# Local softmax: the row maximum is subtracted on TensorE inside PSUM instead of on VectorE

**Profiler page.** One profiled execution on the slowest core, in us unless ns is written; L12 is line 12 of the kernel. 1 busy time (PEld: TensorE's weight loads), 2 busy tenths in 40 slices (PEclk: granted clock), 3 DMA queues, 4 the chain that ended last, 5 costly groups with the idle time before them and its releaser, 6 DMA issues. The chain is left out here.

```text
span 609.9 us, 14218 instructions; the slowest of 8 cores (589.4 to 609.9 us)
## 1 busy us (share of the span) xinstructions
PE 534.8 (88%) x5088; PEld 392.4 (64%) x5088; DVE 479.4 (79%) x1085; ACT 416.1 (68%) x795; POOL 286.9 (47%) x232
## 2 busy tenths in 40 slices
PE   0569599999999559999999997899999999999984
PEld 0245256556665337877788775677887777887773
DVE  5747276667662879999999878999999999898852
ACT  1752365555556157888889878687898888898773
POOL 9345130000000686647776438767665777544610
PEclk9986688888888679999999999999999999999997
DMA  4059730000000032232432530353222622141220
GB/s 116 0 123 174 246 112 1 1 2 1 2 1 0 1 94 67 64 92 71 105 77 77 146 89 2 105 147 102 72 71 71 178 71 70 44 123 49 72 71 9
DMA packets 24148, 44.47 MB, mean 73 GB/s; under 512 B 4752, under 2 KB 9248, under 8 KB 23696
## 3 DMA queue, kind: packets, MB, share of 16 engines
q1 hardware_dynamic: 22672, 41.89, 25.6%
q0 software_dynamic: 688, 1.41, 1.7%
q10 hardware_dynamic: 720, 0.26, 0.2%
HBM read 19.30 MB, written 0.13 MB: 32 GB/s over the span
## 5 line engine op out<-in xcount | busy, mean ns | idle before, releaser
L793 POOL TENSOR_TENSOR rotn<-rot,rnorm 128x512 f32<-128x512 f32 x82 | 84.8, 1044 | 82.1 <-ACT rnorm L1019 70.3
L467 DVE TENSOR_REDUCE part<-ps_ring 128x1 f32<-128x512 f32 x128 | 81.9, 685 | 31.9 <-PE ps_ring L548 31.2
L518 ACT ACTIVATE prob<-ps_exp 128x1024 f32<-128x1024 f32 x64 | 65.4, 1024 | 44.5 <-PE ps_exp L567 44.3
L776 POOL TENSOR_TENSOR tab<-rope_sb,scales 128x256 f32<-128x256 f32 x21 | 19.5, 927 | 118.0 <-POOLq L388 111.7
L789 POOL TENSOR_TENSOR rot<-rot 128x512 f32<-128x512 f32 x42 | 53.5, 1275 | 43.0 <-DVE rot L859 43.0
L548 PE MATMUL ps_ring<-ks,qs 128*128 128x512 f32 x128 | 55.4, 524 | 3.3 <-DMA ks<-w_lo 2.7
L991 ACT ACTIVATE kT<-turns 64x512 f32<-64x512 f32 x84 | 49.5, 589 | 9.7 <-PE turns L1098 8.6
L577 PE MATMUL ps_o<-prob,vs 128*32 128x256 f32 x512 | 47.7, 450 | 7.7 <-ACT prob L518 7.7
L1098 PE MATMUL turns<-ident,rotn 128*128 128x128 f32 x328 | 47.6, 278 | 6.1 <-POOL rotn L793 3.6
L1109 PE MATMUL qvp<-w_hi,x_hi 128*128 128x512 f32 x82 | 40.4, 493 | 13.3 <-issue 7.0
L784 POOL TENSOR_TENSOR rot<-rot 128x512 f32<-128x512 f32 x40 | 50.1, 1274 | 0.0
(11 more groups left out here) (159 smaller groups left out, 1310.2 us busy)
## 6 DMA issues: line engine op xcount, KB each, us to landing
vwin<-vtile SPq DMA_DIRECT2D x120, 128.0 KB, 2.4
w_raw<-in_lqkv SPq DMA_DIRECT2D x18, 512.0 KB, 4.5
vwin<-vtile SPq DMA_DIRECT2D x80, 64.0 KB, 2.0
wo_sb<-in_lwo SPq DMA_DIRECT2D x6, 512.0 KB, 7.3
w_sb<-in_lw SPq DMA_DIRECT2D x6, 384.0 KB, 8.0
ks<-w_hi SPq DMA_DIRECT2D x8, 256.0 KB, 4.6
w_sb<-in_lw SPq DMA_DIRECT2D x6, 192.0 KB, 8.0
xin<-in_x_all SPq DMA_DIRECT2D x4, 256.0 KB, 7.5
```

Of the source, the lines that this page charges most:

```text
L467: dve.tensor_reduce(part[:, h % 2, t, c + k:c + k + 1], ps_ring[:, n % RING, :], AX.X, ALU.max).then_inc(v_ring, 1)
L518: act.activation(prob[:, w % PSLOTS], ps_exp[:, w % 2], ACT.Exp, scale=GD ** -0.5).then_inc(a_exp, 1)
L793: pool.tensor_tensor(rotn[:, part, HEADS[h]], rot[:, part, HEADS[h]], rnorm[:, part, HEADS[h]].unsqueeze(2).broadcast_to([P, PAIRS, HD]), ...
```

**Starting point.**

- time before, median of 3 runs: 598.77 us (598.5 to 602.96)
- the profiled execution: time of its slowest core: span 609.9 us (cores from 589.4 to 609.9)
- busy, slowest core: PE / DVE / ACT / POOL: 534.8 / 479.4 / 416.1 / 286.9 us
- busy in the 100 us from 400 to 500: PE / DVE / ACT / POOL: 97.70 / 94.31 / 83.08 / 66.93 us

**Computes.**

```python
sim = jnp.einsum('bhwie,bhwje->bhwij', bq, bk2) * QK_SCALE
sim = jnp.where(mask, -jnp.finfo(sim.dtype).max, sim)
attn = jax.nn.softmax(sim, -1)
out = jnp.einsum('bhwij,bhwje->bhwie', attn, bv2)
...
for i in range(DEPTH):
    x = attn_layer(shift_tokens(x), Wqkv[i], q_scale[i], k_scale[i], Wo[i]) + x
    x = ffn_layer(shift_tokens(x), ln_g[i], ln_b[i], W1[i], b1[i], W2[i], b2[i]) + x
```

**Change tried.** The row maximum is written negated, as fp32r, to `less`. TensorE adds it to the scores in PSUM by a matmul of an identity with `less` broadcast over the 64 keys of each head, one for each half. ACT's exponential then reads PSUM and writes `prob`. VectorE's subtraction, which read PSUM and wrote `prob`, is gone. The key projection of the next tile, which waited for the subtraction to have read the bank, now waits for the exponential.

```diff
-        mx = sb("mx", [P, NH])
+        less = sb("less", [P, NH], F32R)
+        ident_m = sb("ident_m", [P, P], F32R)
...
             def maxima(n, h):
                 dve.wait_ge(p_s[h], at(n))
-                dve.tensor_reduce(mx[:, HEADS[h]], ks[:, h, :].rearrange("p (h k) -> p h k", k=KEYS), AX.X,
-                                  ALU.max).then_inc(v_max[h], 1)
-
-            def less_max(n, h):
-                dve.wait_ge(v_max[h], at(n))
-                need(dve, p_pt[h], at(n - 1))
-                dve.tensor_tensor(prob[:, HEADS[h]], ks[:, h, :].rearrange("p (h k) -> p h k", k=KEYS),
-                                  mx[:, HEADS[h]].unsqueeze(2).broadcast_to([P, PAIRS, KEYS]),
-                                  ALU.subtract).then_inc(v_sub[h], 1)
+                need(dve, p_less[h], at(n - 1))
+                dve.tensor_reduce(less[:, HEADS[h]], ks[:, h, :].rearrange("p (h k) -> p h k", k=KEYS), AX.X,
+                                  ALU.max, negate=True).then_inc(v_max[h], 1)
...
-                 (maxima, 0, 1, at), (clamp_q, None, 0, at), (less_max, 0, 1, at), (maxima, 1, 1, at),
-                 (less_max, 1, 1, at), (denominators, 0, 1, at), (scale_y, None, 2, fed), (sum_k, 0, 0, kv),
+                 (maxima, 0, 1, at), (clamp_q, None, 0, at), (maxima, 1, 1, at), (denominators, 0, 1, at), (scale_y, None, 2, fed), (sum_k, 0, 0, kv),
...
             def exponentials(n, h):
-                act.wait_ge(v_sub[h], at(n))
-                act.activation(prob[:, HEADS[h]], prob[:, HEADS[h]], ACT.Exp).then_inc(a_exp[h], 1)
+                act.wait_ge(p_less[h], at(n))
+                need(act, p_pt[h], at(n - 1))
+                act.activation(prob[:, HEADS[h]].rearrange("p h k -> p (h k)"), ks[:, h, :], ACT.Exp).then_inc(a_exp[h], 1)
...
             def keys(n, h):
-                need(pe, v_sub[h], at(n - 1))
+                need(pe, a_exp[h], at(n - 1))
                 need(pe, v_rotk[h], kv(n - 1))
...
+            def subtract_max(n, h):
+                pe.wait_ge(v_max[h], at(n))
+                pe.wait_ge(v_const, 8)
+                pe.matmul(ks[:, h, :].rearrange("p (h k) -> p h k", k=KEYS), ident_m[:],
+                          less[:, HEADS[h]].unsqueeze(2).broadcast_to([P, PAIRS, KEYS]), start=False, stop=True,
+                          skip_group_check=True).then_inc(p_less[h], 1)
...
-                 (variance, None, 2, fed), (keys, 0, 0, kv), (turn_probabilities, 0, 1, at), (keys, 1, 0, kv),
+                 (subtract_max, 0, 1, at), (variance, None, 2, fed), (subtract_max, 1, 1, at), (keys, 0, 0, kv), (turn_probabilities, 0, 1, at), (keys, 1, 0, kv),
```

More of the change, by code:

```diff
@@ L675, in stage_d @@
             sem(f"a_{n}") for n in ("lnk", "lnq", "nk", "nq", "ysq", "lnv", "rstd", "gelu"))
-        (v_rotq, v_rotk, v_ssq, v_ssk, v_max, v_sub, v_den, v_rden, v_on) = (
-            pair(f"v_{n}") for n in ("rotq", "rotk", "ssq", "ssk", "max", "sub", "den", "rden", "on"))
+        (v_rotq, v_rotk, v_ssq, v_ssk, v_max, p_less, v_den, v_rden, v_on) = (
+            pair(n) for n in ("v_rotq", "v_rotk", "v_ssq", "v_ssk", "v_max", "p_less", "v_den", "v_rden", "v_on"))
         v_xhi, v_xlo, v_clk, v_clq, v_y, v_yn0, v_yn, v_hid, v_edge, v_x = (
@@ L823, in constants @@
                 dve.tensor_copy(ident_b[:], ident[:]).then_inc(v_const, 1)
+                dve.tensor_copy(ident_m[:], ident[:]).then_inc(v_const, 1)
             def split_share(n):
```

**After the run.** The edit cost 4.5% of the run time.

The changed kernel takes 628.29 us (median of 4 runs, 625.09 to 631.78) against 598.87 us before (median of 4 runs, 598.5 to 602.96); the ratio is 1.0452, with a 95% interval of 1.0395 to 1.0508. The run of 631.78 us showed a lower clock on two cores and is left out of the ratio, so the loss is put at 4.5%, about 27 us, and not at the 29 us between the medians. The profiled execution after took 629.86 us, with a span of 627.3 us on its slowest core.

What follows compares the result with a forecast made beforehand. The prediction took stage D to be bound by the chain from one tile's scores to the next tile's projections, mostly through PE. A delay of 1.0 to 1.3 us per tile made 20 to 26 us; taking 21 gave 620 us, range 606 to 630.

Steps and rivals of the forecast that it cites:

- the path runs through PE and ACT, not through VectorE: Stage D's loop: the chain from one tile's scores to the next tile's projections counts, and runs mostly through PE.
- VectorE's saving: Stage D: two subtractions of 687 ns per tile leave VectorE, 27.5 us over 20 tiles, but PE rarely waits for them.
- The rival: Stage D: VectorE's order paces the loop; its shorter list brings about 580 us; faster by over 1% got chance 0.06.
- The sum: Stage D: the later release of the score banks makes PE 1.0 to 1.3 us later per tile, 20 to 26 us over twenty.
- keys of half 0 at 0.5 us later: Next tile's key projection, half 0: it waits for the exponential of half 0 and goes about 0.5 us later.
- the stages behind the keys of half 1: PE's transposes of half 1 and what follows: behind the waiting keys of half 1, they come 1.0 to 1.3 us later.
- some tiles have no such full chain: Stage D's twenty tiles: some lack the full chain of delays, so 21 us was taken from 20 to 26 us.

**Why the prediction was right.**

**The main cause.** The kernel became 27 us slower because the key projection of the next tile, which overwrites the scores in PSUM, had to wait for ACT's exponential in place of VectorE's subtraction, and because ACT ran the exponential of half 1 only behind the squares of the next tile's keys of half 0. The two halves, which had run side by side, became one chain: exponential of half 0, keys of half 0, their squares, exponential of half 1, keys of half 1. The kernel before with this one wait changed, and nothing else, took 1.0479 times the time before (626.67 us); the whole change took 1.0452 times (628.29 us). The changed kernel with ACT's two stages in the other order took 1.0132 times the time before (605.75 us), so the order is worth about 19 us. That swap was not run in the kernel before, so it is not shown that all of the 19 us is loss from the change.

**That the path runs through PE and ACT, not through VectorE.** The prediction gave VectorE's saving, two subtractions of 687 ns in each of 20 tiles, no worth, because PE hardly waited for them. That held. VectorE's three largest waits in the changed kernel, from 240 to 600 us (who waits, who released it, us in total, times, longest), show where the saving went:

```profile
DVE hidden L953 <- PE ff L1213: 19.4, 15, 1.3
DVE less L905 <- PE ksD L1150: 16.7, 24, 2.3
DVE ssum L888 <- ACT sqD L997: 11.4, 19, 0.9
```

The first is VectorE waiting for the up projection of the feed-forward layer, which stands behind the delayed keys in PE's list. Before, the corresponding wait was 0.5 us, in one place. The plainest sign is the changed kernel with ACT's order swapped, in which the keys of half 1 come only 0.27 us late and not 1.24: its usual tile is still 0.04 to 0.21 us longer than before the change, although VectorE has 1.4 us less to do in it.

**The rival, that VectorE's list paces the loop (about 580 us).** It falls with these waits: VectorE has less to do and waits longer. It also falls by a comparison of two kernels in which the keys wait for the exponential. The one that keeps the subtraction took 1.0479 times the time before, and the one that has the matmul in its place 1.0452 times, with intervals that overlap. Exchanging 27 us of VectorE's work for the matmuls is worth a few us at most: in the traces, the stretch from the second to the last tile takes 371.05 us with the subtraction and 366.98 us with the matmul.

**The sum.** The prediction put the next tile's keys of half 0 at 0.5 us later and the stages behind the keys of half 1 at 1.0 to 1.3 us later. That makes 20 to 26 us for twenty tiles; it took 21 us and so 620 us. 628.29 us came, inside the range of 606 to 630. In a usual tile, counted from the scores of half 1, the keys of half 0 were 0.44 us late and the products with the values, which follow the keys of half 1, 1.04 us late. So the chain and its size per usual tile were right, and the total was too small: 27 us came and not 21. The prediction went to the lower part of its 20 to 26 us "because some tiles have no such full chain". From one tile's input conversion to the next there are 19 distances from the second to the last tile. Twelve grew by 1.04 to 1.16 us, as the sum had it. Seven grew by more, 1.39 to 1.66 us, and the prediction has no term for these.

Five of the seven, those of 1.56 to 1.66 us, are just the tiles in which VectorE was quicker before. In them VectorE's clamp of the query norms took 0.16 us, and not the 0.98 us of the usual tile, so the first subtraction, which follows it, started while the scores of half 1 were still being made. The kernel before, such a tile:

```profile
335.76 1.08 PE L1154 MATMUL ksD<-kT,qT 128*32 128x128 f32 x32
335.87 0.16 DVE L892 TENSOR_SCALAR clamped<-ssum 128x16 f32<-128x16 f32 x1
335.99 0.69 DVE L908 TENSOR_TENSOR probD<-ksD,mx 128x512 f32<-128x512 f32 x1
...
339.77 1.08 PE L1173 MATMUL turns<-vwin,pT 128*32 128x128 f32 x32
```

The same tile in the changed kernel:

```profile
335.28 1.08 PE L1150 MATMUL ksD<-kT,qT 128*32 128x128 f32 x32
...
336.29 0.48 PE L1158 MATMUL ksD<-less,ident_m 128*128 128x512 f32 x1
...
336.81 0.60 ACT L1046 ACTIVATE probD<-ksD 128x512 f32<-128x512 f32 x1 [0.76 <-PE ksD L1158]
...
340.94 1.08 PE L1176 MATMUL turns<-vwin,pT 128*32 128x128 f32 x32
```

Now the subtraction stands in PE's list behind the scores of half 1, so VectorE's early finish can't be used: ACT idles 0.76 us for the matmul. From the scores to the products with the values it was 4.01 us and is 5.66 us, 1.65 us more; in the usual tile 4.60 and 5.64. The usual tile and the quick one are now equally long in this stretch. This is also part of why the changed kernel with ACT's order swapped, 605.75 us, still stands above the time before: its usual tiles end this stretch 0.06 us late, but its quick ones take 4.65 us there in place of 4.01. The five quick ones make 3.2 us of the 6.2 us by which its 19 distances exceed those before.

The other two of the seven have causes of their own. The distance of 1.46 us holds no scores, because one of its tiles gives keys only, so the prediction was right that the chain is missing there; with the one wait changed alone it was as long as before. Here TensorE's granted clock was 0.50 from 374.5 to 377 us, the lower of its two levels (1.2 and 2.4 GHz), and the six matmuls of the keys started 0.42 to 0.57 us after one another, where they had started 0.23 to 0.32 us apart at a clock of 1.00 before. TensorE had been busy for 1.14 of the 2.5 us before the clock fell, and for just as long at the same place in the kernel before, where it did not fall; why it fell here stays open. In the distance of 1.39 us VectorE stood idle 0.31 us ahead of the conversion, for nothing that the trace shows.

**What the matmuls cost.** The sum gave the two matmuls no term of their own. Put into the kernel before by themselves, they cost 3.5 us (601.23 us against 597.70): nothing in the usual tile, where PE waited for the subtraction at that place, and 0.40 to 0.43 us in each of the five quick ones, 2.1 us together. Where the rest lies isn't shown.

**What to carry to other kernels.**

When a change moves the last read of a buffer to a later engine, follow the release: list what that engine has ahead of it in its fixed order, and see whether one of those entries waits for the very work that the buffer now holds up; here that turned two overlapping halves into one chain, and the order of two entries on ACT was worth about 19 us. Taking work off an engine that was 94% busy was worth a few us at most here, because almost nobody waited for its result, and two matmuls a tile given to an engine that was 97% busy cost 3.5 us, because in most tiles they filled a wait. A stage moved into another engine's list also inherits that list's order, and loses the head start that it had in some tiles.

**What the hardware showed besides.**

VectorE's clamp of 128x16 values has two durations, and the longer one follows GpSimd. In most tiles of the kernel before it ran beside GpSimd's addition, as here:

```profile
458.97 2.52 POOL L784 TENSOR_TENSOR rot<-rot 128x512 f32<-128x512 f32 x2
459.31 0.98 DVE L892 TENSOR_SCALAR clamped<-ssum 128x16 f32<-128x16 f32 x1
```

The row holds two additions of about 1.26 us, so by estimate (half of the row's time) the first ends at about 460.23; the clamp ends at 460.29. In the tile where it took 0.16 us, at 335.87, GpSimd was idle. The Trainium skill, page "SBUF — State Buffer", section "Who interferes with whom", says that such an instruction of VectorE can take the port pair that it shares with GpSimd, and that whoever comes second is blocked until the other is done; the trace agrees, with 0.98 us against 0.16 us and with the two ends 0.06 us apart.

The exponential of 128x512 values took 594 ns (median of 40) reading PSUM, in the changed kernel, and 630 ns (median of 40) reading SBUF, in the kernel before, so the change made it no slower by its new source.
